# Statistics and weight rounding moved between the steps of an attention and feed-forward kernel

### What does this kernel compute?

```python
def _layernorm(x, axis=-1, eps=1e-05):
    m = jnp.mean(x, axis=axis, keepdims=True)
    v = jnp.var(x, axis=axis, keepdims=True)
    return (x - m) / jnp.sqrt(v + eps)
...
        scores = jnp.einsum('bhqd,bhkd->bhqk', q, k) / jnp.sqrt(jnp.float32(kc))
        p_attn = jax.nn.softmax(scores, axis=-1)
        out = jnp.einsum('bhqk,bhkd->bhqd', p_attn, v)
...
            return jnp.dot(x.astype(E4M3), w.astype(E4M3), preferred_element_type=out_dtype)
        ff_gate = _qdot(x, w_gating[0])
        gate_value = jax.nn.gelu(ff_gate)
        ff1 = _qdot(x, w_gating[1])
        activations = gate_value * ff1
        outputs = _qdot(activations, w_linear)
...
    x = x + jnp.tanh(g_xattn[0]) * _L0_xattn_ref(_layernorm(x, axis=-1), ...)
    x = x + jnp.tanh(g_ffn[0]) * _L0_ffn_ref(_layernorm(x, axis=-1), ...)
```

### What does the change do?

SyncE asks for the tile's expanded parts ahead of the first part writes in every step, and sends the trip of the first-half maxima after the three first writes and ahead of the other five. GpSimd adds and rounds weights two steps later (steps 2 to 7 where it was 0 to 5), in steps 2 and 3 with the rounding behind the residual; its second normalisation is that of tile k-2 instead of k-1 and stands near the head of the step. VectorE takes the second statistics of tile k-2 in slot 1, where it took those of tile k-1 in slot 7; ScalarE applies them in slot 4, where it did in slot 2.

```diff
--- before.py
+++ after.py
@@ -361,19 +361,17 @@
             def step(k, project, split, bring, maxima, exps, finish, turned):
                 if exps:
                     max_trip(k, 1)
-                if bring and k < 0:
+                if bring:
                     bring_in(k + 2)
                 if k == -2:
                     load_consts()
                 if split:
                     send_first(k + 3)
-                if bring and k >= 0:
-                    bring_in(k + 2)
+                if maxima:
+                    max_trip(k + 1, 0)
                 if split:
                     send_second(k + 3)
                     send_third(k + 3)
-                if maxima:
-                    max_trip(k + 1, 0)
             run_steps(step)
             for b in range(TILES // 2):
                 sp.wait_ge(out_ready, b + 1)
@@ -465,26 +463,29 @@
                     pool.wait_ge(b_loaded, 16 * B_DMAS)
                 if split:
                     split_first(k + 3)
+                if turned:
+                    second_norm(k - 2)
                 if split and k < 0:
                     split_second(k + 3)
                 if project:
                     rotate_by_cos(k + 4)
                 if split and k >= 0:
                     split_second(k + 3)
-                if k in range(6):
-                    add_weights(k // 2, k % 2)
+                if k >= 2:
+                    add_weights((k - 2) // 2, k % 2)
+                if k >= 4:
+                    round_weights((k - 2) // 2, k % 2)
                 if project:
                     rotate_by_sin(k + 4)
-                if k in range(6):
-                    round_weights(k // 2, k % 2)
                 if k == -3:
                     first_rstd(2, EARLY, TILES)
                 if finish:
                     residual(k - 1)
-                    second_norm(k - 1)
+                if k in (2, 3):
+                    round_weights(0, k % 2)
             run_steps(step)
 
-
+            second_norm(TILES - 2)
             residual(TILES - 1)
             second_norm(TILES - 1)
 
@@ -612,7 +613,7 @@
                                              ACT.Exp, scale=SCORE_SCALE).then_inc(exp_done, 1)
                     if j == 1 and split:
                         take_part0(k + 3)
-                    if j == 2 and turned:
+                    if j == 4 and turned:
                         apply_second(k - 2)
                     if j == 3 and split:
                         take_part1(k + 3)
@@ -767,10 +768,13 @@
                         divide(k - 1, 3)
                     if j == 4 and maxima:
                         lower(k + 1, 0)
-                    if j == 7 and finish:
-                        second_stats(k - 1)
-                        second_moments(k - 1)
+                    if j == 1 and turned:
+                        second_stats(k - 2)
+                        second_moments(k - 2)
             run_steps(step)
+
+            second_stats(TILES - 2)
+            second_moments(TILES - 2)
 
             for part in range(4):
                 divide(TILES - 1, part)
```

### What does the profiler show before the change?

One profiled execution on the slowest core, in us unless ns is written; L12 is line 12 of the kernel. 1 busy time (PEld: TensorE's weight loads), 2 busy tenths in 40 slices (PEclk: granted clock), 3 DMA queues, 4 the chain that ended last, 5 costly groups with the idle time before them and its releaser, 6 DMA issues.

```text
span 210.3 us, 3790 instructions
## 1 busy us (share of the span) xinstructions
PE 147.5 (70%) x1361; PEld 70.4 (33%) x1364; DVE 145.4 (69%) x209; ACT 119.7 (57%) x201; POOL 89.2 (42%) x104
## 2 busy tenths in 40 slices
PE   0372288265987888895795796799797868569940
PEld 0150247012433333442352243234343323226630
DVE  6404698947577965974984985968995057956982
ACT  0253054033595973974974585457678896366911
POOL 7247348071366496397398267803012121300001
PEclk9998558855599997999999589559999999979985
DMA  4699977494492392491382292700000000000025
GB/s 98 192 344 291 290 172 139 76 194 106 94 169 46 73 184 49 96 189 21 82 189 39 55 202 48 142 13 0 2 5 3 0 3 0 2 0 0 3 50 150
DMA packets 22010, 20.03 MB, mean 95 GB/s; under 512 B 3132, under 2 KB 19644, under 8 KB 21992
## 3 DMA queue, kind: packets, MB, share of 16 engines
q1 hardware_dynamic: 19496, 15.85, 36.1%
q10 hardware_dynamic: 2448, 3.80, 6.3%
q0 software_dynamic: 48, 0.13, 0.3%
HBM read 12.31 MB, written 7.34 MB: 93 GB/s over the span
## 4 chain that ended last, share of the span: by engine, by line
PE 27%; issue 21%; SPq 12%; POOL 10%; DVE 9%; DMA 9%; ACT 9%; ACTq 1%; POOLq 1%
PE pv_ps L899 11%; PE ring L883 5%; DMA parts_dram<-parts 5%; DVE max_cols L714 5%; ACT probs L611 4%; SPq L328 4%; PE misc L833 3%; SPq L335 3%; PE ring L870 3%; PE misc L920 2%; POOL w_up L413 2%; SPq L359 2%; POOL w_sum L408 2%; DMA q_exp<-max_low 2%; DMA x_sb<-in_x 2%
## 5 line engine op out<-in xcount | busy, mean ns | idle before, releaser
L714 DVE TENSOR_REDUCE max_cols<-ring 128x4 f32<-128x1024 f32 x64 | 76.4, 1208 | 14.1 <-PE ring L870 13.8
L611 ACT ACTIVATE probs<-ring 128x1024 f32<-128x1024 f32 x64 | 64.7, 1020 | 28.0 <-PE ring L883 27.9
L899 PE MATMUL pv_ps<-probs,v_ext 128*32 128x256 f32 x512 | 38.4, 422 | 6.2 <-DVE o_t L731 3.4
L883 PE MATMUL ring<-q_exp,k_exp 50*128 50x256 bf16 x256 | 27.2, 297 | 10.0 <-DVE max_cols L714 5.6
L870 PE MATMUL ring<-k_exp,q_exp 48*128 48x256 bf16 x256 | 27.8, 304 | 6.5 <-ACT probs L611 2.9
L899 PEld LDWEIGHTS pv_ps<-probs,v_ext 128*32 128x32 f32 x512 | 14.7, 117 | 21.1 <-issue 9.6
L833 PE MATMUL misc<-xn_sb,w_proj 128*64 128x256 f32 x42 | 15.9, 506 | 7.9 <-DVE xn_sb L684 7.3
L422 POOL TENSOR_TENSOR left<-qk,parts 128x512 f32<-128x512 f32 x8 | 9.8, 1220 | 26.3 <-ACT parts L558 23.7
L458 POOL TENSOR_TENSOR x_sb<-x_sb,attn_y 128x256 f32<-128x256 f32 x8 | 5.8, 729 | 31.1 <-ACT attn_y L571 31.1
L883 PEld LDWEIGHTS ring<-q_exp,k_exp 50*128 50x128 bf16 x256 | 8.0, 97 | 32.2 <-DVE max_cols L714 13.6
L870 PEld LDWEIGHTS ring<-k_exp,q_exp 48*128 48x128 bf16 x256 | 12.2, 104 | 14.6 <-ACT probs L611 6.0
(11 more groups left out here) (87 smaller groups left out, 242.4 us busy)
## 6 DMA issues: line engine op xcount, KB each, us to landing
q_exp<-parts_dram SPq DMA_DIRECT2D x16, 192.0 KB, 3.9
k_exp<-parts_dram SPq DMA_DIRECT2D x16, 192.0 KB, 4.5
w_stage<-in_w_gating ACTq DMA_DIRECT2D x2, 1024.0 KB, 8.7
parts_dram<-parts SPq DMA_DIRECT2D x32, 64.0 KB, 3.2
parts_dram<-parts SPq DMA_DIRECT2D x16, 96.0 KB, 2.3
parts_dram<-parts SPq DMA_DIRECT2D x8, 192.0 KB, 3.3
w_stage<-in_w_linear ACTq DMA_DIRECT2D x1, 1024.0 KB, 16.9
parts_dram<-parts SPq DMA_DIRECT2D x8, 128.0 KB, 2.7
```

Source lines behind the costliest of these rows:

```text
L611: nc.scalar.activation(probs[:, j % 4].rearrange("p s r -> p (s r)"), ring_of("exp", k, j)[:], ACT.Exp, scale=SCORE_SCALE).then_inc(exp_do ...
L714: nc.vector.tensor_reduce(max_cols[:, half, :, 2 * h:2 * h + 2], ring_of("max", i, j)[:].rearrange("p (s c t) -> p s c t", s=S, c=KC), AX. ...
L883: mm = nc.tensor.matmul(dst[:, (s * KC + c) * T:(s * KC + c + 1) * T], k_exp[i % 3][side, at + c * P:at + (c + 1) * P], q_exp[i % 3][side, ...
L899: mm = nc.tensor.matmul(pv_ps[32 * g:32 * g + 32, m * T:(m + 1) * T], v_ext[:, (i * KC + c) * S * H + s * H + 4 * m + 2 * j + hl, :], prob ...
```

### How fast was the old version?

| what | before |
| --- | --- |
| median of three runs (lowest to highest) | 210.9 us (210.87 to 212.41) |
| profiled execution: time, span | 212.08 us, 210.3 us |
| TensorE matmul busy | 147.5 us, 70% of the span |
| VectorE busy | 145.4 us, 69% |
| ScalarE busy | 119.7 us, 57% |
| GpSimd busy | 89.2 us, 42% |
| granted TensorE clock, 85.3 to 101.5 us | 1.00 |
| granted TensorE clock, 133.5 to 149.5 us | 0.72 |
| transpose of o_t (once in a step) starts at | 69.14, 85.31, 101.48 us |

### What was expected?

GpSimd was taken to set the end of weight-rounding steps, then maximum and exponential with copies and transposes to be the limit. 9 us from five steps plus 1.5 us from the trip: 10.5 us less, 200.4 us, 8 in 10 between 196 and 205.5.

### Faster or slower?

Faster: a run takes 6.9% less time than it did.

The changed kernel took 196.29 us (median of four runs, 195.61 to 197.64) where the kernel before took 210.88 us: a ratio of 0.9315, 95% interval 0.9272 to 0.9358; the medians are 14.6 us apart. Slow executions, more than 1.5% above the fastest of their kernel, are left out of a ratio, which need not be the quotient of the two medians beside it.

The account below looks back on a forecast made before the run.

Parts of the forecast that it names:

- VectorE's waits for the residual go: End of steps that still round weights: VectorE's idle wait for GpSimd's residual, 3.18 us in the step shown, disappears.
- 17.4 us, in five of the steps: Total over the kernel of VectorE's waits for the residual, all five of which were to go.
- About 1.8 us back in each of five steps, 9 us: Per step, ScalarE's lost 2.34 us less some 0.5 us of new crowding by statistics in slot 1.
- When the bubble closes: In the steps, maximum and exponential (1208 and 1020 ns a slot), with copies and transposes in slots 0 to 4, become the limit.
- The earlier trip of the first-half maxima: Takes up to 3.3 us of PE's waits, over five times; 1.5 us counted, since later part writes can delay the next tile.
- The late weight work and the tail unchanged: Weight work moved to later steps, and the kernel's tail, were taken as unchanged.
- The rival: Late part writes hold ScalarE's first part copy every step; some 0.5 us longer in five steps, 213.5 us; slower: 0.04.

### Why the prediction held, and which terms were off

The main cause of the 14.6 us is that VectorE no longer waits for GpSimd's residual in the middle of the steps. Its list runs in order, so the statistics that waited 3.2 us for the residual behind a 2.3 us rounding kept the next maxima waiting too, and through the PSUM buffers that maxima and scores share PE and ScalarE after them. Moving the statistics one step later, alone, took 0.957 of the time before; leaving them and putting the residual ahead of the rounding, alone, took 0.955. Two edits to two different engines' lists take this wait away, and give 4.3% and 4.5%. Both also take GpSimd's second normalisation from right behind the residual, where it waited 0.77 us a step for VectorE's moments; no run parts that from the main cause. The second part is the order of SyncE's transfers, with the expanded query and key parts asked for first and the trip (the small transfers that bring the first-half maxima, max_high and max_low, to q_exp) ahead of five of the eight part writes: alone it took 0.980. Statistics and transfers together took 0.938, their product, and the whole change 0.9315.

The Trainium skill, "PSUM — Partial Sum Buffer", section "Engine vs sequencer instructions", has the queues of ScalarE, VectorE and GpSimd as strictly first in, first out. The trace agrees: the maximum behind the statistics began at 97.90 us, right after them, though PE had its scores done at 94.97 us and VectorE had stood idle for 3.18 us.

The prediction was 200.4 us; 196.29 us is at the low edge of its range of 196 to 205.5 us. It forecast 10.5 us less, and 14.6 us came. Point by point; a stretch is the time from one transpose of o_t, which comes once a step, to the next, in the one profiled execution of a kernel:

- VectorE's waits for the residual go: right. In the changed kernel's steps with maxima no statistics wait for it.
- "17.4 us, in five of the steps", all of which go: misread. One of the five, 5.48 us, lay in the last step, where no maxima follow, and is still there. Inside there were four, 11.9 us. The list of waits, which gives the longest of a group, would have told it.
- About 1.8 us back in each of five steps, 9 us: the total came near, partly by luck. Taking the wait away, alone, was worth 9.2 us in the one way and 9.6 us in the other (4.3% and 4.5% of 212.65 us). But the four stretches with the wait gave 4.8 us of it with the statistics moved and 7.0 us with the residual put ahead, and one stretch that never had the wait gave 2.8 and 3.3 us. With SyncE's order as well, the change as it is, the four became 2.87, 2.65, 2.66 and 2.94 us shorter, 11.1 us in all.
- When the bubble closes, the maximum and the exponential with the copies and transposes become the limit: near. In the second stretch of the changed kernel VectorE works 12.1 of 13.5 us, but PE 12.4 us and ScalarE 11.5 us, so no single engine is shown to set the step.
- The earlier trip of the first-half maxima, 1.5 us of the 3.3 us that PE waited for max_low: mis-sized. The new order of transfers alone measured 2.0% (1.3 to 2.7%), some 4.2 us of 212.65 us. I had only PE's waits in view. The first max_low of all, ahead of step 0, was sent 4.2 us after it was ready, behind five part writes, and 2.35 us in the changed kernel; it had no line in my sum. And in the steps the two parts work together: in the first stretch, which took 16.17 us before, SyncE's order alone left 16.20 us, the statistics moved alone left 16.20 us, and both together 13.73 us.
- The late weight work and the tail unchanged: right for the tail. From the last transpose of o_t to the end it is 39.70 us before and 39.65 us after. The step that took over weight work (GpSimd busy 6.0 us in place of 1.9 us) is 1.1 us longer, but at a clock of 0.86 in place of 1.00. With the weight work there and a clock of 1.00, in the changed kernel with only the trip put back behind the writes, it was 11.04 us against 10.71 us before; without the weight work there but at 0.86, with statistics and transfers alone changed, it was 11.80 us.
- The clock had no term. Step 5 had no wait to remove and still lost 2.8 us: PE's granted clock was 0.72 before and 1.00 after, and its busy time there fell from 14.23 to 10.89 us. The wait also hid the clock: before, three stretches at 0.89, 1.00 and 0.92 took 16.17 us each. In the changed kernel and with either single edit, the wait gone or cut to 0.9 us, the same stretches took 12.86 to 14.48 us at 0.99 to 1.00, and 15.66 to 16.20 us at 0.89 to 0.90. That the changed kernel's four all ran at 1.00 is not a sure gain of the change: with SyncE's order alone, one stretch was 17.90 us at 0.89 where before it took 16.17 us at 1.00, with the same wait in it.
- The rival, part writes so late that the loop through memory sets the step: it did not come. The steps are 12.9 to 13.5 us long, and ScalarE's waits for stored parts come to 5.8 us in the whole kernel, 6.3 us before.

The Trainium skill, "Perfetto Trace Analysis", section "Optimization Strategy", says that one gap repeated through a stretch, on the engine that should be saturated, can mean that buffers are short. Here 3.16, 3.18 and 3.18 us repeated, and they went with the same three PSUM buffers as before; it was the order of two lists.

What stays open: how SyncE's 2% divides between the trip and the parts brought in earlier (the trip alone put back behind the writes: 0.941, interval 0.934 to 0.949), whether GpSimd's order of the weight work adds anything (0.938 without it, 0.9315 with it, intervals that overlap), and whether fewer waits are what kept the clock up.

### What carries over to other kernels?

Where engines run their lists in order, look for a consumer that stands in front of independent work, and for long work of no urgency that stands in front of its producer; moving either past the other was enough here (0.957 and 0.955). Split a group's total wait by where each wait lies before multiplying: one of five here held up nothing. Neither VectorE's wait (3.18 us) nor what ScalarE lost by it (2.34 us) was the gain of a step, which was 2.65 to 2.94 us with both parts changed and as little as nothing with one. Two delays in one step can each hide what the other is worth: here each part alone left the first stretch at 16.20 us, and both together brought it to 13.73 us, so try them together before dropping one.

### What did the runs show of the hardware?

The granted clock of PE is at 1.2 GHz in parts of a run and 2.4 GHz in others (in the page before, slices of the span at 0.5 and at 0.9 or more), and in this kernel that moves a whole step. The stretch up to step 6's transpose, with the same work on PE, took 15.97 us at a mean of 0.72 of full speed, 13.73 us at 0.88 (SyncE's order alone) and 13.17 us at 1.00 (the changed kernel). Ahead of the stretch at 0.72 PE had been busy 12.59 of 15.8 us, at a mean of 0.82; the changed kernel's dip to 0.86 came after a stretch with 10.89 of 13.2 us busy at 1.00. What sets it off was not tested. The issue of a part write held SyncE for about 0.6 us, for 64 as for 192 KB, so the five writes ahead of the first trip took from 44.84 to 48.06 us of its time.
